# Gates' transposes and their copy placed at the end of stage A's programs

## The chip, the cores and the metric

The kernel runs on one core of one Trainium2 chip. The metric is device time of one execution in microseconds (us), taken as the median of several runs. A span is the time from the first to the last instruction of the one execution that the profiler recorded.

## The reference, cut to what matters

The input is 8192 tokens (128 sequences of 64) of 256 numbers, and a condition per sequence. Attention comes first, and then a mixture of eight experts, in which each expert picks the 1024 tokens with the highest gate:

```python
h = _ln(x, ln1_g, ln1_b) + silu(t) @ W_ada.T + b_ada
q, k, v = split(h @ Wqkv.T);  q, k = _ln(q), _ln(k)          # 16 heads of 64
x = x + (softmax(q k^T / 8) v) @ Wout.T
tok = x.reshape(-1, 256)
gate = softmax(tok @ Wgate.T, axis=-1)                        # 8192 x 8
vals, idx = top_k(gate.T, 1024)                               # per expert
y = gelu(ln(tok[idx]) @ fc1s.T + b1s) @ fc2s.T + b2s
tok = tok.at[idx].add(y * vals)
```

## The kernel before

Stage A (attention, and the gates) walks over 64 tiles of 128 tokens. Each engine has its own program, a list of steps i = 0 to 70; a tile's work is spread over successive steps (projection one step behind, scores three, output projection five, gates six, the storing of the row seven). Steps 0 to 7 and 60 to 70 are written out, the ones between run in a loop. The steps after 64 have no projection left to do and drain the last tiles. Semaphores order the engines.

What matters of stage A here is its last two steps. In step 69, VectorE forms the gates of the last tile (63): a softmax over eight logits, written into `gates` (L550, tile 63's columns of a 128 x 4 x 128 buffer that has columns of all tiles) and into `row` (L552), which also raises `gate_done` to 64. GpSimd then works through twelve small operations of a Newton iteration (`newton`, L325) that yield `rstd`, the reciprocal standard deviation of the last rows. In step 70, VectorE waits for it (`newt_step`) and writes the normalised row (`tok_apply`, L425). SyncE waits for that row and issues its transfer to `tokx` in HBM (L294). That is the last thing that stage A issues; then all engines meet at the end of the block (L115 is the line to which the meeting is put down).

Stage B finds, for each expert, the gates to take. It needs the gates of all tiles turned, so that a partition holds one expert's gates of some tiles: TensorE transposes the four 128 x 128 blocks of `gates` into a PSUM bank (L1412), VectorE copies the bank to `seg` (L1171), and forms `high` from the upper 16-bit half of each gate (L1173). `seg` is a slice of `y`, a tile of stage B and C. Then come 15 rounds of a search (`search_round`: VectorE L1179 counts two candidates, ScalarE L1397 a third, TensorE L1416 and L1419 sum the counts over partitions, VectorE L1185 and L1189 pick the next candidates), then a list of the chosen tokens. Meanwhile SyncE loads the biases and the first expert's weights (L1093 to L1097).

Stage C runs the experts: GpSimd gathers 1024 rows by index (L1143), TensorE turns them (L1473), and the two layers of the expert follow (L1488, L1505 to L1510), with ScalarE's gelu (L1369) and splits into a high and a low part between them. GpSimd adds the results into the output (L1156).

The core of the search's beginning, before:

```python
for g in range(SEG):                                             # TensorE, L1412
    last = nc.tensor.transpose(tr_bank[0][:, g * P:(g + 1) * P], gates[:, g, :], ident)
last.then_inc(seg_full, 1)
...
nc.vector.tensor_copy(cand[:], first_cand).then_inc(cand_done, 1)          # VectorE, L1169
dve.wait_ge(seg_full, 1)
nc.vector.tensor_copy(seg, tr_bank[0][:]).then_inc(seg_done, 1)            # L1171
dve.wait_ge(seg_done, 1)
nc.vector.tensor_scalar(high, halves_of[:, :, 1], 65536.0, None, ALU.mult) # L1173
```

`tr_bank[0]` of stage B and `qkv_bank[0]` of stage A are the same bank of PSUM, bank 0. In stage A's last steps its first eight columns hold the logits.

Of the kernel before, what the change touches and what calls it, by code (L numbers as in the profile page):

```python
# [20 lines left out]
P = 128  # L21
# [7 lines left out]
BANK = 512  # L29
# [13 lines left out]
LAST_SKEW = 7  # L43
# [4 lines left out]
def need(eng, sem, value):  # L48

    if isinstance(value, int) and value <= 0:  # L50
        return
    eng.wait_ge(sem, value)


def dma_count(t, ring, slot, each=16):

    return (t - slot) * (each // ring) + each


def build(nc, x, condT, wqkvT, woutT, wadaT, cols, wgT, fc1T, b1c, fc2T, b2, consts, ids, out):  # L60
    NTOK = x.shape[0]
    NT = NTOK // P
    CAP = NTOK // E
    SEG = NT // (P // E)
    CH = CAP // P
    assert NT % UNROLL == 0 and SEG == UNROLL and SEG * P == BANK and CH == E == 8

    tokx = nc.dram_tensor("tokx", (NTOK, ROW), F32, kind="Internal").ap()
    out_rows = out.rearrange("b n d -> (b n) d")

    ctx = ExitStack()
    with ctx:
        def sb(name, shape, dt=F32, scope=ctx):
            return scope.enter_context(nc.sbuf_tensor(name, shape, dt))

        def sem(name):
            return ctx.enter_context(nc.semaphore(name))

        def sems(name, n):
            return [sem(f"{name}{k}") for k in range(n)]  # L80

        bank = [ctx.enter_context(nc.psum_tensor(f"bank{k}", [P, BANK], F32)) for k in range(5)]
        duo = ctx.enter_context(nc.psum_tensor("duo", [P, 2, BANK], F32))
        bank += [duo[:, 0, :], duo[:, 1, :], ctx.enter_context(nc.psum_tensor("bank7", [P, BANK], F32))]


        const_sb = sb("const_sb", [P, 6 * P])
        ident, same_expert, earlier, tiles_before, tile_step, tile_shift = (
            const_sb[:, k * P:(k + 1) * P] for k in range(6))
        col_sb = sb("col_sb", [P, cols.shape[1]])  # L90
        b_ada, ln1_g, ln1_b, mlp_g, mlp_b = (col_sb[:, 2 * k:2 * k + 2] for k in range(5))
        qg, qb, kg, kb = (col_sb[:, 10 + k:11 + k] for k in range(4))

        gates = sb("gates", [P, SEG, P])

        tok = sb("tok", [P, 4, D])
        row = sb("row", [P, 4, ROW])
        stored = sems("stored", 4)
        ids_sb = sb("ids_sb", [P, ids.shape[1]])

        s_const = sem("s_const")
        stage_a(nc, sb, sem, sems, ExitStack(), bank, NT, SEG, x, condT, wqkvT, woutT, wadaT, cols, wgT,
                consts, ids, tokx, out_rows, const_sb, col_sb, ids_sb, ident, b_ada, ln1_g, ln1_b,
                qg, qb, kg, kb, gates, tok, row, stored, s_const, duo)
        stage_bc(nc, sb, sem, sems, ExitStack(), bank, NT, CAP, SEG, CH, fc1T, b1c, fc2T, b2, ids_sb,
                 tokx, out_rows, ident, same_expert, earlier, tiles_before, tile_step, tile_shift, mlp_g, mlp_b,
                 gates, stored)


def stage_a(nc, sb, sem, sems, scope, bank, NT, SEG, x, condT, wqkvT, woutT, wadaT, cols, wgT, consts,  # L110
            ids, tokx, out_rows, const_sb, col_sb, ids_sb, ident, b_ada, ln1_g, ln1_b, qg, qb, kg, kb,
            gates, tok, row, stored, s_const, duo):
    NW = 3 * H * HD // BANK
    NO = PAIRS * D // (KD * BANK)
    with scope:  # L115
# [55 lines left out]
        def hid(n):  # L171
# [3 lines left out]
        qkv_bank, tr_bank = bank[0:3], bank[3:5]  # L175
# [28 lines left out]
        op_full, other_half, tok_done, gt_full, tokT_done, gate_full, gmax_done, gexp_done, ginv_done, gate_done = (  # L204
            sem(n) for n in ("op_full", "other_half", "tok_done", "gt_full", "tokT_done", "gate_full", "gmax_done",
                             "gexp_done", "ginv_done", "gate_done"))

        def live(t):

            return not isinstance(t, int) or 0 <= t < NT  # L210
# [14 lines left out]
        def over_tiles(eng, step):  # L225
            for i in range(PEEL):
                step(i, i % UNROLL)
            with nc.Fori(PEEL // UNROLL, (NT - AHEAD) // UNROLL, engines=(eng.engine,), hint_back_edge=True) as j:
                for u in range(UNROLL):
                    step(j * UNROLL + u, u)  # L230
            for i in range(NT - AHEAD, NT + LAST_SKEW):
                step(i, i % UNROLL)
# [138 lines left out]
        def _(dve):  # L371
# [48 lines left out]
            def tok_apply(i, u):  # L420
                t, r = i - 6, (u - 6) % 4
                if live(t):
                    dve.wait_ge(newt_step, NEWT_OPS * (i + LN_AHEAD + 1))
                    need(dve, stored[r], dma_count(t - 4, 4, r, 32))
                    nc.vector.tensor_scalar(row[:, r, 0:D], tok[:, r, :], tok_sum[:, r % 2, 1:2],  # L425
                                            rstd[:, (u - 1) % 2, LN2:NS], ALU.add, ALU.mult).then_inc(row_done, 1)

            def ln_apply(i, u):
                t, r = i + LN_AHEAD, (u + LN_AHEAD) % 4
                if live(t):  # L430
                    dve.wait_ge(newt_step, NEWT_OPS * (t + 1))
                    need(dve, xt_full, t - 1)
                    nc.vector.tensor_scalar(xn[:, r % 2, :], xs[:, r, :], ln_sum[:, r % 2, 1:2],
                                            rstd[:, (u - 1) % 2, LN1:LN2], ALU.add, ALU.mult).then_inc(xn_done, 1)
# [18 lines left out]
            def step(i, u):  # L453
# [56 lines left out]
                def low_o(b):  # L510
                    t, r = i - 4, (u - 4) % 2
                    if live(t):
                        seq = slice(b * SEQ, (b + 1) * SEQ)
                        dve.wait_ge(ohi_done, 2 * t + b + 1)
                        need(dve, op_full, t - 1)
                        nc.vector.tensor_tensor(o_lo[:, r, :, seq], duo[:, b, :].rearrange("p (c n) -> p c n", n=SEQ),
                                                o_hi[:, r, :, seq].bitcast(F32), ALU.subtract).then_inc(olo_done, 1)
# [37 lines left out]
                        low_weights(n)  # L555
                if not (isinstance(i, int) and i == 0):
                    ln_apply(i - 1, u - 1)
                tok_apply(i - 1, u - 1)
                low_o(0)
                low_o(1)  # L560
# [50 lines left out]
            centre(2)  # L611
            ln_apply(-1, -1)
            over_tiles(dve, step)

        @block.scalar
# [139 lines left out]
        def _(pe):  # L755
            pe.wait_ge(ada_in, 32)
            pe.wait_ge(silu_done, 1)
            for o in range(KD):
                for k in range(KD):
                    last = nc.tensor.matmul(qkv_bank[o][:, 0:P], wada_sb[:, k, o * P:(o + 1) * P], cond_sb[:, k, :],  # L760
                                            start=k == 0, stop=k == KD - 1)
# [205 lines left out]
                project(i, u)  # L967

            over_tiles(pe, step)


def stage_bc(nc, sb, sem, sems, scope, bank, NT, CAP, SEG, CH, fc1T, b1c, fc2T, b2, ids_sb, tokx,
             out_rows, ident, same_expert, earlier, tiles_before, tile_step, tile_shift, mlp_g, mlp_b, gates,
             stored):
    ROUNDS = BITS // 2
    HI_ROUNDS = (BITS - 16) // 2
    CANDS = 3
# [10 lines left out]
    with scope:  # L988
        def a(name, shape, dt=F32):
            return sb(name, shape, dt, scope)  # L990
# [44 lines left out]
        y = a("y", [P, 4, BANK])  # L1035
# [2 lines left out]
        res = a("res", [P, SLOTS, D])  # L1038


        high, low, offset, seg = (y[:, k, :] for k in range(4))
        over, level, chosen = high, low, seg
        level_n, rank = gT[:, 0, :], gT[:, 1, :]
        marks, vote_mark = res[:, 0:4, :].rearrange("p (k s) d -> p k (s d)", s=2), gT[:, 1, :]
# [1 line left out]
        tr_bank, fc1_bank, fc2_bank = bank[0:2], bank[2:4], bank[4:6]  # L1046
# [3 lines left out]

        b2_in, f1_in, f2_in = (sem(n) for n in ("b2_in", "f1_in", "f2_in"))
        b1_in = sems("b1_in", 2)
        seg_full, seg_done, high_done, low_done, offset_done, cand_done, count_done, vote_done, total_full = (
            sem(n) for n in ("seg_full", "seg_done", "high_done", "low_done", "offset_done", "cand_done",
                             "count_done", "vote_done", "total_full"))
        base_done, picked = sem("base_done"), sem("picked")
        marks_done, before_full, before_done, scan_done, fits_done, chosen_done, lane_full, lane_done = (
# [109 lines left out]
        def _(dve):  # L1167
            halves_of = seg.bitcast(U16).rearrange("p (c h) -> p c h", h=2)
            nc.vector.tensor_copy(cand[:], first_cand).then_inc(cand_done, 1)  # L1169
            dve.wait_ge(seg_full, 1)  # L1170
            nc.vector.tensor_copy(seg, tr_bank[0][:]).then_inc(seg_done, 1)  # L1171
            dve.wait_ge(seg_done, 1)
            nc.vector.tensor_scalar(high, halves_of[:, :, 1], 65536.0, None, ALU.mult).then_inc(high_done, 1)  # L1173
            dve.wait_ge(high_done, 1)

# [232 lines left out]
        @block.tensor  # L1408
        def _(pe):

            for g in range(SEG):
                last = nc.tensor.transpose(tr_bank[0][:, g * P:(g + 1) * P], gates[:, g, :], ident)  # L1412
            last.then_inc(seg_full, 1)
            for n in range(ROUNDS):
                need(pe, picked, n)
                nc.tensor.matmul(vote_bank[:, 0:CANDS], same_expert, votes_fix, start=True, stop=False)  # L1416
# [10 lines left out]
            for g in range(SEG):  # L1427
                last = nc.tensor.transpose(tr_bank[1][:, g * P:(g + 1) * P], chosen[:, g * P:(g + 1) * P], ident)
            last.then_inc(lane_full, 1)
            pe.wait_ge(lane_done, 1)  # L1430
            for q in range(EP):
                last = nc.tensor.transpose(tr_bank[0][:, q * P:(q + 1) * P], chosenT[:, q, :], ident)
            last.then_inc(tile_full, 1)
            pe.wait_ge(tiles_done, 1)
            for k, lhsT in enumerate((tiles_before, tile_shift)):
                last = nc.tensor.matmul(sel_bank[:, 4 + k * EP:4 + (k + 1) * EP], lhsT, tiles_n[:], start=True, stop=True)
# [160 lines left out]
```

## Time and profile before

| what | value |
|---|---|
| median of 3 runs | 1623.47 us (1622.97 to 1624.35) |
| the profiled execution's own time | 1623.61 us |
| its span | 1621.5 us |
| TensorE busy | 1524.8 us (94%) |
| VectorE busy | 1279.7 us (79%) |
| ScalarE busy | 1072.7 us (66%) |
| GpSimd busy | 950.8 us (59%) |
| mean granted TensorE clock | 0.968 |

Busy times are shares of the whole span and average over stages with different limits. A time in the trace counts from the first instruction. The granted clock is 1.00 at TensorE's full clock and 0.50 at half of it. Stage A ends near 1160 us, the search and the lists of tokens end near 1220 us, and the experts take the rest.

### The profile page before, as it was taken

How to read it: one execution, taken by the hardware profiler on the slowest of the kernel's cores; microseconds unless marked ns; L12 is line 12 of the kernel's file. 1: busy time of each engine (PE TensorE's matmuls, PEld its weight loads, DVE VectorE, ACT ScalarE, POOL GpSimd, SP SyncE). 2: the span in 40 equal slices, each digit the busy share in tenths (PEclk: the TensorE clock that was granted, in tenths of full speed). 3: DMA queues.
4: the chain of work that ended last, by engine and by line, in shares of the span. 5: the costliest groups of instructions: out<-in, count | busy, mean ns of one | idle time of the engine just before them, and what ended most of it. 6: DMA issues, size and time to landing. Idle time of an engine off the chain costs nothing. (4 is left out here: it accounts for less than half of the span.)

```text
span 1621.5 us, 46564 instructions
## 1 busy us (share of the span) xinstructions
PE 1524.8 (94%) x15704; PEld 1278.1 (79%) x15705; DVE 1279.7 (79%) x2956; ACT 1072.7 (66%) x2315; POOL 950.8 (59%) x1585
## 2 busy tenths in 40 slices
PE   4999999999999999999999999998536999999997
PEld 3788888888888888888888888886435888888886
DVE  7989999999999998998989989887475555555543
ACT  3677677776776776776776777776325556766553
POOL 5765655656656556556566556555114687777773
PEclk9999999999999999999999999999657999999999
DMA  4001100101001001001001011011201344334432
GB/s 164 24 12 31 37 26 29 36 26 34 31 26 39 26 26 39 26 26 39 26 30 36 26 30 35 25 30 31 104 26 61 72 105 99 94 71 97 89 50 27
DMA packets 56616, 75.52 MB, mean 47 GB/s; under 512 B 8160, under 2 KB 50272, under 8 KB 54496
## 3 DMA queue, kind: packets, MB, share of 16 engines
q1 hardware_dynamic: 44256, 57.55, 10.9%
q0 software_dynamic: 12288, 17.05, 6.3%
q8 instruction: 40, 0.66, 0.2%
q14 instruction: 32, 0.26, 0.1%
HBM read 49.14 MB, written 25.43 MB: 46 GB/s over the span
## 5 line engine op out<-in xcount | busy, mean ns | idle before, releaser
L348 POOL TENSOR_TENSOR prob<-prob,p_inv 128x512 f32<-128x512 f32 x128 | 135.3, 1058 | 379.9 <-DVE p_inv L508 379.9
L790 PE MATMUL bank<-w_hi,h_hi 128*128 128x512 f32 x768 | 328.9, 428 | 5.9 <-DVE raw L471 3.7
L790 PE MATMUL bank<-w_hi,h_lo 128*128 128x512 f32 x768 | 306.1, 399 | 0.0
L790 PE MATMUL bank<-w_lo,h_hi 128*128 128x512 f32 x768 | 306.0, 398 | 0.0
L360 POOL TENSOR_TENSOR raw<-raw,rstd 128x512 f32<-128x512 f32 x256 | 263.2, 1058 | 5.0
L661 ACT ACTIVATE sq<-raw 128x512 f32<-128x512 f32 x256 | 156.1, 626 | 118.4 <-DVE raw L471 110.6
L863 PE MATMUL bank<-wo_both,o_hi 128*128 128x512 f32 x512 | 192.1, 408 | 0.0
L680 ACT COPY pT<-bank 64x256 f32<-64x256 f32 x512 | 186.7, 365 | 7.4 <-PE bank L846 1.1
L479 DVE TENSOR_REDUCE ss<-sq 128x8 f32<-128x512 f32 x256 | 167.2, 674 | 12.1 <-ACT sq L661 11.0
L790 PEld LDWEIGHTS bank<-w_hi,h_hi 128*128 128x128 f32 x768 | 145.9, 190 | 36.2 <-POOL w_lo L308 4.1
L790 PEld LDWEIGHTS bank<-w_hi,h_lo 128*128 128x128 f32 x768 | 145.5, 189 | 34.6
L471 DVE COPY raw<-bank 128x512 f32<-128x512 f32 x256 | 168.4, 679 | 2.7 <-PE bank L790 2.7
L790 PEld LDWEIGHTS bank<-w_lo,h_hi 128*128 128x128 f32 x768 | 146.4, 191 | 24.1
L1282 DVE TENSOR_TENSOR y_lo<-y,y_hi 128x512 fp32r<-128x512 f32 x128 | 88.5, 701 | 85.7 <-ACT y_hi L1374 85.7
L1369 ACT ACTIVATE y<-bank,b_sb 128x512 f32<-128x512 f32 x128 | 87.8, 686 | 80.5 <-PE bank L1488 47.2
L624 ACT ACTIVATE ln_junk<-xs,ln_sum 128x256 f32<-128x256 f32 x64 | 32.6, 509 | 159.7 <-DVE ln_sum L409 159.7
L846 PE MATMUL bank<-const_sb,raw 128*128 128x128 f32 x1024 | 135.4, 275 | 0.5 <-ACT pT L680 0.4
L846 PEld LDWEIGHTS bank<-const_sb,raw 128*128 128x128 f32 x1024 | 119.7, 146 | 11.0 <-issue 1.2
L861 PE MATMUL bank<-wo_both,o_lo 128*128 128x256 f32 x448 | 126.7, 283 | 0.0
L1156 POOL DMA_INDIRECT out_x<-res,idx x64 | 105.0, 1641 | 13.9 <-issue 9.2
L863 PEld LDWEIGHTS bank<-wo_both,o_hi 128*128 128x128 f32 x512 | 97.6, 191 | 16.8
L1488 PE MATMUL bank<-gT_hi,f_hi 128*128 128x512 f32 x256 | 104.3, 407 | 2.6 <-DVE gT_lo L1273 1.9
(172 smaller groups left out, 3777.3 us busy)
## 6 DMA issues: line engine op xcount, KB each, us to landing
tokx<-row SPq DMA_DIRECT2D x64, 132.0 KB, 1.8
xs<-in_x SPq DMA_DIRECT2D x64, 128.0 KB, 2.1
xr<-in_x SPq DMA_DIRECT2D x64, 128.0 KB, 2.2
out_x<-tok SPq DMA_DIRECT2D x64, 128.0 KB, 2.0
f_raw<-in_fc1T SPq DMA_DIRECT2D x8, 1024.0 KB
f_raw<-in_fc2T SPq DMA_DIRECT2D x8, 1024.0 KB, 4.8
raw<-in_wqkvT SPq DMA_DIRECT2D x4, 512.0 KB, 5.8
v_sb<-in_wqkvT SPq DMA_DIRECT2D x2, 512.0 KB, 7.8
```

Source lines behind the costliest of these rows:

```text
L348: nc.gpsimd.tensor_tensor(part, part, p_inv[:, half, :].unsqueeze(2).broadcast_to((P, HB, SEQ)), ALU.mult).then_inc(prob_done, 1)
L360: nc.gpsimd.tensor_tensor(view, view, scale, ALU.mult).then_inc(qkn_done, 1)
L471: nc.vector.tensor_copy(raw[:, r, b * BANK:(b + 1) * BANK], qkv_bank[b % 3][:]).then_inc(raw_done, 1)
L479: nc.vector.reduce_sum(ss[:, b * HB:(b + 1) * HB], sq[:, b % 2, :].rearrange("p (h d) -> p h d", d=HD), axis=AX.X).then_inc(red_done, 1)
L661: nc.scalar.activation(sq[:, b % 2, :], raw[:, r, b * BANK:(b + 1) * BANK], ACT.Square).then_inc(sq_done, 1)
L680: last = nc.scalar.copy(pT[b * SEQ:(b + 1) * SEQ, half * 4:half * 4 + 4, j, :], src[j * HD:(j + 1) * HD, :, b * SEQ:(b + 1) * SEQ])
L790: last = nc.tensor.matmul(qkv_bank[b % 3][:], hh[:, r, k, :], ww[:, k, cut], start=n == 0, stop=n == 3 * KD - 1)
L846: last = nc.tensor.transpose(tr_bank[k % 2][:, c * P:(c + 1) * P], src[:, c * P:(c + 1) * P], ident)
L861: nc.tensor.matmul(op_bank[:, 0:D], o_lo[:, r, c, :], wo_both[:, c, 0, :], start=False, stop=False)
L863: last = nc.tensor.matmul(op_bank[:], o_hi[:, r, c, :], both, start=c == 0, stop=c == PAIRS - 1)
L1156: nc.gpsimd.indirect_dma_start(out_rows, bass.IndirectOffsetOnAxis(ap=idx[:, r, c:c + 1], axis=0), res[:, c % SLOTS, :], None, compute_op= ...
L1488: last = nc.tensor.matmul(fc1_bank[n % 2][:], w[:, cut], g[:, unit, k, :], start=i == 0, stop=i == 3 * KD - 1)
```

## The change

The four transposes and the copy move from the start of stage B to the end of stage A's programs. TensorE, after its last step, waits for `gate_done` of all 64 tiles and transposes the four blocks of `gates` into bank 0. VectorE, in its last step and ahead of the last `tok_apply`, waits for them and copies the bank into `seg_keep`, a new tile of 128 x 512 fp32 that is allocated ahead of all tiles of the stages (just behind `gates`) and lives through both. Stage B's `seg` is now `seg_keep`; `y` keeps its size. VectorE's wait for the copy ahead of L1173 is gone.

```diff
         gates = sb("gates", [P, SEG, P])
+        seg_keep = sb("seg_keep", [P, BANK])
+        seg_full, seg_done = sem("seg_full"), sem("seg_done")
...
                 if not (isinstance(i, int) and i == 0):
                     ln_apply(i - 1, u - 1)
+                if isinstance(i, int) and i == NT + LAST_SKEW - 1:
+                    dve.wait_ge(seg_full, 1)
+                    nc.vector.tensor_copy(seg_keep[:], qkv_bank[0][:]).then_inc(seg_done, 1)
                 tok_apply(i - 1, u - 1)
...
             over_tiles(pe, step)
+            pe.wait_ge(gate_done, NT)
+            for g in range(SEG):
+                last = nc.tensor.transpose(qkv_bank[0][:, g * P:(g + 1) * P], gates[:, g, :], ident)
+            last.then_inc(seg_full, 1)
...
-        high, low, offset, seg = (y[:, k, :] for k in range(4))
+        high, low, offset = (y[:, k, :] for k in range(3))
+        seg = seg_keep[:]
...
             nc.vector.tensor_copy(cand[:], first_cand).then_inc(cand_done, 1)
-            dve.wait_ge(seg_full, 1)
-            nc.vector.tensor_copy(seg, tr_bank[0][:]).then_inc(seg_done, 1)
-            dve.wait_ge(seg_done, 1)
             nc.vector.tensor_scalar(high, halves_of[:, :, 1], 65536.0, None, ALU.mult).then_inc(high_done, 1)
...
-            for g in range(SEG):
-                last = nc.tensor.transpose(tr_bank[0][:, g * P:(g + 1) * P], gates[:, g, :], ident)
-            last.then_inc(seg_full, 1)
             for n in range(ROUNDS):
```

## Rows read from the trace of the kernel before

**Rows 1.** The page: 40 equal slices of the span, busy tenths and TensorE's granted clock.

```profile
PE   4999999999999999999999999998536999999997
...
PEclk9999999999999999999999999999657999999999
```

**Rows 2.** The chain of waits, 1140 to 1168 us: start, length, what.

```profile
1159.97 0.04 issue
1160.02 1.10 PE bank L1412 x4
...
1161.14 0.70 DVE y L1171
...
1161.87 0.44 DVE y L1173
...
1162.33 1.43 DVE res L1179 x4
...
1164.89 1.43 DVE res L1179 x4
```

**Rows 3.** Timeline, 1148 to 1166 us: start, length, engine, line, what [idle before].

```profile
1155.97 0.23 DVE L552 TENSOR_SCALAR row<-g_exp,g_inv 128x8 f32<-128x8 f32 x1
...
1158.52 0.19 POOL L325 TENSOR_TENSOR rstd<-rstd,newt 128x1 f32<-128x1 f32 x1
1158.75 0.41 DVE L425 TENSOR_SCALAR row<-tok,tok_sum,rstd 128x256 f32<-128x256 f32 x1 [2.24 <-POOL rstd L325]
1159.23 0.33 SPq L294 DMA_DIRECT2D tokx<-row  x1
...
1160.02 0.17 DVE L1169 COPY cand<-ids_sb 128x4 f32<-128x4 f32 x1 [0.86 <-PEq L115]
1160.02 1.09 PE L1412 MATMUL bank<-const_sb,gates 128*128 128x128 f32 x4 [5.02 <-PEq L115]
...
1163.67 0.16 DVE L1181 TENSOR_TENSOR base<-cand,ids_sb 128x4 f32<-128x4 f32 x1
1163.75 0.42 DVE L1183 CAST y<-y 128x512 f32<-128x512 uint16 x1
```

**Rows 4.** Groups of instructions, 613.6 to 614.95 us, in stage A's loop.

```profile
L360 POOL TENSOR_TENSOR raw<-raw,rstd 128x512 f32<-128x512 f32 x2 | 2.1, 1066 | 0.0
L471 DVE COPY raw<-bank 128x512 f32<-128x512 f32 x2 | 1.3, 675 | 0.0
```

**Rows 5.** One line's instructions, the whole span: ns least/median/most, first and last start.

```profile
L360 POOL TENSOR_TENSOR raw<-raw,rstd x256: 1036/1046/1177, 44.1 to 1115.4; 128x512 f32<-128x512 f32 x128
...
L471 DVE COPY raw<-bank x256: 672/678/693, 32.8 to 1103.1; 128x512 f32<-128x512 f32 x128
```

**Rows 6.** DMA busy tenths of the 40 slices of 1159 to 1200 us.

```profile
DMA  0426778899994100000000000000000000000000
```

**Rows 7.** Timeline, 1194 to 1250 us: the first use of an expert's weights.

```profile
1201.71 2.16 ACT L1335 CAST f_hi<-f_raw 128x512 fp32r<-128x512 f32 x4
```

**Rows 8.** Chain of waits, 1228 to 1250 us.

```profile
1231.62 5.46 PE bank L1488 x12
...
1240.69 0.70 ACT y L1369
```

**Rows 9.** Stretches: length, PE, PEld, DVE, ACT, POOL busy (x count), PEclk, DMA, GB/s.

```profile
1134.50:1135.00 0.50, 0.11 (x1) 0.11 (x2) 0.47 (x2) 0.00 (x0) 0.34 (x3) 0.93 0.80 231
...
1141.50:1142.00 0.50, 0.50 (x4) 0.40 (x3) 0.00 (x0) 0.00 (x0) 0.38 (x2) 0.75 0.00 0
...
1148.00:1149.00 1.00, 1.00 (x7) 0.85 (x7) 0.71 (x5) 0.36 (x2) 0.31 (x2) 0.79 0.00 0
...
1152.00:1153.00 1.00, 0.51 (x3) 0.18 (x1) 0.42 (x1) 0.00 (x0) 0.00 (x0) 1.00 0.00 0
...
1155.00:1156.00 1.00, 0.00 (x0) 0.00 (x0) 0.75 (x6) 0.36 (x2) 0.35 (x2) 0.70 0.00 0
...
1237.00:1238.00 1.00, 1.00 (x19) 0.96 (x19) 0.00 (x0) 0.86 (x2) 0.00 (x0) 0.84 0.00 0
```

More of the change, by code:

```diff
@@ L103, in build @@
                 consts, ids, tokx, out_rows, const_sb, col_sb, ids_sb, ident, b_ada, ln1_g, ln1_b,
-                qg, qb, kg, kb, gates, tok, row, stored, s_const, duo)
+                qg, qb, kg, kb, gates, tok, row, stored, s_const, duo, seg_keep, seg_full, seg_done)
         stage_bc(nc, sb, sem, sems, ExitStack(), bank, NT, CAP, SEG, CH, fc1T, b1c, fc2T, b2, ids_sb,
                  tokx, out_rows, ident, same_expert, earlier, tiles_before, tile_step, tile_shift, mlp_g, mlp_b,
-                 gates, stored)
+                 gates, stored, seg_keep)
 def stage_a(nc, sb, sem, sems, scope, bank, NT, SEG, x, condT, wqkvT, woutT, wadaT, cols, wgT, consts,
             ids, tokx, out_rows, const_sb, col_sb, ids_sb, ident, b_ada, ln1_g, ln1_b, qg, qb, kg, kb,
-            gates, tok, row, stored, s_const, duo):
+            gates, tok, row, stored, s_const, duo, seg_keep, seg_full, seg_done):
     NW = 3 * H * HD // BANK
@@ L969, in _ @@
             over_tiles(pe, step)
+            pe.wait_ge(gate_done, NT)
+            for g in range(SEG):
+                last = nc.tensor.transpose(qkv_bank[0][:, g * P:(g + 1) * P], gates[:, g, :], ident)
+            last.then_inc(seg_full, 1)
 def stage_bc(nc, sb, sem, sems, scope, bank, NT, CAP, SEG, CH, fc1T, b1c, fc2T, b2, ids_sb, tokx,
              out_rows, ident, same_expert, earlier, tiles_before, tile_step, tile_shift, mlp_g, mlp_b, gates,
-             stored):
+             stored, seg_keep):
     ROUNDS = BITS // 2
@@ L1052, in stage_bc @@
         b1_in = sems("b1_in", 2)
-        seg_full, seg_done, high_done, low_done, offset_done, cand_done, count_done, vote_done, total_full = (
-            sem(n) for n in ("seg_full", "seg_done", "high_done", "low_done", "offset_done", "cand_done",
+        high_done, low_done, offset_done, cand_done, count_done, vote_done, total_full = (
+            sem(n) for n in ("high_done", "low_done", "offset_done", "cand_done",
                              "count_done", "vote_done", "total_full"))
```

## The prediction

> **What bounds the kernel now.** I read the page first. TensorE's slices are full but for three places: the first, slices 29 to 31 (1135 to 1257 us), and the last [rows 1]. The change lies in the second of them, and there the granted clock falls too. So the price of the change is read from that stretch alone, not from busy shares of the span.
>
> The chain of waits between 1140 and 1168 us comes next. Its pieces follow one another without a gap: all engines are released at 1159.97, TensorE transposes for 1.10 us, VectorE copies for 0.70, forms `high` for 0.44, and the first count starts at 1162.33 [rows 2]. In this stretch TensorE and VectorE take turns and nothing runs beside the four transposes or the copy; each microsecond of either is one of the kernel.
>
> The timeline tells what ends stage A. GpSimd's last Newton operation ends at 1158.52 + 0.19 = 1158.71; the last row starts at 1158.75, VectorE having waited 2.24 us for it; its transfer is issued at 1159.23 and done issuing at 1159.56; then comes the release [rows 3]. So stage A ends when the Newton steps end, and VectorE waits through most of them; TensorE has by then been idle for most of the 5.02 us ahead of L1412 [rows 3]. That is the place into which the change puts its work.
>
> **What it removes.** Today L1173 starts at 1161.87 [rows 2]. After the change nothing stands between it and L1169, which starts at 1160.02 [rows 3]. How soon a 512-element operation follows a four-element one that it needn't wait for is seen a little later: L1183 starts 1163.75 - 1163.67 = 0.08 us behind L1181 [rows 3]. So L1173 would start at 1160.02 + 0.08 = 1160.10, which is 1161.87 - 1160.10 = 1.77 us earlier. From the other side, if it had to see L1169 finished (0.17) and then be let go (0.04, the gap in the chain at the release [rows 2]), it would start at 1160.23: 1.64 us. I take 1.77, since no wait is written between the two. ScalarE's count and TensorE's first product of the vote are no later than that: both engines are free from the release on.
>
> **What it adds, and what covers it.** The gates of tile 63 are complete when L552 ends, 1155.97 + 0.23 = 1156.20. With 0.04 us from one engine to the next [rows 2], TensorE can start at 1156.24. The clock at 1156.2 is already at its lower level (it fell at about 1155.4: the stretch from 1155 shows 0.70, that is 0.40 us at full and the rest at half) [rows 9], the level at which the four transposes took 1.10 us. So they end at 1157.34. The copy starts 0.04 later and takes 0.70: to 1158.08. The row's operation L425 stands behind the copy on VectorE, but could not start before 1158.75 anyway. The cover is 1158.75 - 1158.08 = 0.67 us. Behind L425 waits SyncE's L294, and behind that the release of all engines: whatever the copy is later than 1158.75 is paid in full. TensorE has nothing queued behind its transposes but the meeting, to which it comes at 1157.4, ahead of SyncE's 1159.56. The moved step issues no transfer and passes none: SyncE's and GpSimd's queues are as before. The cost is 0, and above the 0.67 us of cover one for one.
>
> There is one thing on which this cover rests, as GpSimd works beside the copy. In stage A's loop, the same copy (PSUM to SBUF, 128x512) runs beside GpSimd's multiplications: two copies of 675 ns beside two multiplications of 1066 [rows 4], where over the whole span copies take 672 to 693 and multiplications 1036 to 1177 [rows 5]. Neither side waits for the other by anything like the other's length. The Trainium skill (SBUF — State Buffer, Who interferes with whom) says that a VectorE copy in a two-port mode takes the port pair that VectorE shares with GpSimd for the whole instruction, and that GpSimd stands still meanwhile; by that, if this copy were one of them, the Newton steps would stop beside it. The Trainium skill (VectorE: DVE Perf Modes, Why PSUM operands drop a tier) says that such a mode needs both SBUF read ports and that a PSUM operand excludes it; by that the copy stops nothing, and the trace agrees, with its 1066 ns beside copies.
>
> **What carries on to the end.** The 15 rounds follow the first by semaphores, and so do the lists and the gathers. What doesn't move with them is the loading that SyncE starts at the release: it has ended by 1159 + 14 x 1.025 = 1173.4 (the 14th slice is the last that is busy) [rows 6], and the first expert's weights are first used at 1201.71 [rows 7], after the change at 1199.94. That is 26 us after they came. So the whole chain moves by 1.77 us up to the first expert's products at 1231.62 [rows 8].
>
> There the granted clock comes in. The products start at the lower level, and it rises at about 1237.32 (0.84 in the stretch from 1237) [rows 9], 5.70 us after the first. If that distance stays, all that follows moves by 1.77 too. Other rises of this trace bound the distance: TensorE, at work, was at the lower level from 1148.58 (0.79) to 1152.0, 3.42 us, and from 1134.93 (0.93) to 1141.75 (0.75), 6.82 us [rows 9]. At half the clock, products lose half of the time. So the rise could give (5.70 - 3.42) / 2 = 1.14 us more or take (6.82 - 5.70) / 2 = 0.56. The chain is on TensorE until 1240.69 [rows 8], so both are possible. I take no change, the value between them that the profiled execution itself has.
>
> **Sum.** Removed 1.77, added 0, the clock 0: the span goes from 1621.5 to 1619.7, and the execution's own 1623.61 (2.1 us around the span, which the change leaves alone) to 1621.84. The median of the runs is 0.14 us below the profiled execution, so that median becomes 1623.47 - 1.77 = **1621.7 us**, 0.11% less. What a measurement of this kernel can tell from no change is about 0.2%, here 3.25 us: by that measure the forecast is no change. With the bounds it is 1623.47 - 1.77 - 1.14 = 1620.56 to 1623.47 - 1.64 + 0.56 = 1622.39.
>
> **Rivals.**
>
> *The copy holds back the last row.* If GpSimd stands still beside it, the Newton steps that are left stop for its 0.70 us, the last row starts at 1159.45, and the gain is 1.77 - 0.70 = 1.07: 1622.4. If TensorE starts its transposes late for a reason that no row shows, what goes beyond 0.67 us is lost, and at 2.44 us the gain is gone: 1623.5. For it: VectorE's queue is in order, and the copy stands ahead of the row. Against it: copies and multiplications side by side in the loop [rows 4, 5], and a TensorE that has nothing else to do at 1156. The Trainium skill's rule of the shared pair (SBUF — State Buffer, Who interferes with whom) would be the cause of the first of these two cases.
>
> *The clock.* Cheapest and dearest rise are in the bounds above: 1620.6 and, with the 1.77, 1622.3. A gain over 3.25 us lies beyond both together. The Trainium skill (TensorE: Matmul & The Clock Gate, What's actually happening) has it that the monitor behind the clock runs freely and doesn't start with the kernel, so that the rise falls differently in each run; the three distances above differ, as that has it.
>
> *Slower.* `seg_keep` lies ahead of all tiles of the stages, so each of them gets another address, 2 KB further per partition. If one engine's operations in the loop were slower at the new places, 64 tiles would pay. From (1.77 + 3.25) / 64 = 0.078 us a tile on, the kernel is slower by over 0.2%: 1626.7. For it: the GpSimd multiplications differ by up to 141 ns among themselves [rows 5]. Against it: the copies of L471, which write eight different places, all lie within 21 ns, and a tile's path is mostly TensorE's.
>
> *It does nothing*, since the meeting waits for TensorE: no, SyncE's last issue ends 2.2 us behind the new transposes; that would need the first rival.
>
> **Chances.** The forecast with its bounds, 1620.5 to 1622.4: 0.74. The last row held back: 0.05 by GpSimd's standing still (1622.4), 0.10 by a late TensorE (1622.4 to 1623.5). Slower loop, 1624 and above: 0.05 (nearly all of it above 0.2%, where it would be noticed). More than the bounds: 0.06, of which 0.05 above 0.2%, since a gain of 3.25 has no source but addresses and clock together. That gives faster 0.05, same 0.90, slower 0.05. The range is 1620.4 to 1623.4: it takes in the forecast's bounds and nearly all of the first rival, and leaves out slightly more than 1 in 10.
>
> **What would show it.** Right: transposes of `gates` near 1156.3 and a copy into `seg_keep` that ends before 1158.1; L425, L294 and the release at the times of before (counted from L552's end, 2.55 us to L425); L1173 0.08 us behind L1169; the first count at 1162.33 - 1159.97 - 1.77 = 0.59 us behind the release. Rounds still 1164.89 - 1162.33 = 2.56 us apart [rows 2]. Wrong: a copy that ends past GpSimd's last Newton step, Newton steps that stop beside the copy, a rise of the clock at another distance than 5.7 us from the first L1488, or longer multiplications in stage A's loop.

## The result and the profile after

The changed kernel takes 1620.14 us (median of 13 runs, 1618.07 to 1621.65). Before, over as many runs, it is 1622.60 (1620.29 to 1624.56), so the median of the three runs known at the prediction, 1623.47, lay 0.87 us high. The ratio is 0.9985, with an interval of 0.9978 to 0.9992: 2.5 us less, by the interval between 1.3 and 3.6. That is less than the 0.2% below which the prediction speaks of no change, though the interval leaves out 1. 1620.14 lies 0.26 below the range.

The page of the changed kernel: TensorE's busy tenths and its clock in 40 slices are those of [rows 1].

```profile
span 1618.3 us, 46565 instructions
...
PE   4999999999999999999999999998536999999997
...
PEclk9999999999999999999999999999657999999999
```

The chain of waits of the changed kernel, 1140 to 1168 us, corresponds to [rows 2]. The release is followed by the candidates (L1179), the upper halves (L1180) and the first count (L1186); the transposes and the copy are gone from it.

```profile
1159.17 0.04 issue
1159.21 0.17 DVE cand L1179
1159.38 0.34 DVE y L1180
...
1159.74 1.43 DVE res L1186 x4
...
1162.31 1.43 DVE res L1186 x4
```

The timeline of the changed kernel, 1146 to 1167 us, corresponds to [rows 3]. The transposes (L977) start 0.06 us behind the end of the gates (1155.15 + 0.22 = 1155.37), the copy (L562) ends at 1157.27, GpSimd's last Newton operation at 1157.90, and the last row starts at 1157.93. The line of that row names a transfer, `out_x<-tok`, as what it waited for. By the program the row's wait counts the transfers of tile 59, and this one is tile 63's, issued at 1156.14, which only landed 1.8 us later, as the row was starting. What the row waited for is the Newton operation, which ended 0.03 us ahead of it (before 0.04).

```profile
1155.15 0.22 DVE L554 TENSOR_SCALAR row<-g_exp,g_inv 128x8 f32<-128x8 f32 x1
...
1155.43 1.11 PE L977 MATMUL bank<-const_sb,gates 128*128 128x128 f32 x4 [1.25 <-DVE row L554]
...
1156.58 0.69 DVE L562 COPY seg_keep<-bank 128x512 f32<-128x512 f32 x1 [0.89 <-PE bank L977]
...
1157.71 0.19 POOL L327 TENSOR_TENSOR rstd<-rstd,newt 128x1 f32<-128x1 f32 x1
1157.93 0.41 DVE L427 TENSOR_SCALAR row<-tok,tok_sum,rstd 128x256 f32<-128x256 f32 x1 [0.66 <-DMA out_x<-tok]
1158.42 0.33 SPq L296 DMA_DIRECT2D tokx<-row  x1
...
1159.29 0.42 DVE L1180 TENSOR_SCALAR y<-seg_keep 128x512 f32<-128x512 uint16 x1
```

Last row, transfer and release stand to the end of the gates as before: 2.56 us to the row (before 1158.75 - 1156.20 = 2.55). The first count starts 0.58 us behind the release (SyncE's next issue, 1159.16) instead of 2.36.

The two spans differ by 1621.5 - 1618.3 = 3.2 us. They can be divided at three events that both traces have: the release, the first count and the experts' first product. The release lies 0.81 us earlier, which is stage A's scatter (its gates end 0.83 earlier, ahead of anything that the change moves); from there to the first count 1.78 are saved; from that to the experts' first product 0.06 (69.29 against 69.23); from that to the end 0.55 (389.88 against 389.33). The last part fits the granted clock. In the changed kernel the clock fell at 1155.06 and rose at 1233.56, by these stretches, and the first product starts at 1228.97: 4.59 us at the lower level where [rows 9] had 5.70. Half of the 1.11 us between them is 0.55.

```profile
1155.00:1155.50 0.50, 0.07 (x1) 0.07 (x2) 0.49 (x3) 0.00 (x0) 0.38 (x2) 0.56 0.00 0
...
1233.50:1234.00 0.50, 0.50 (x6) 0.23 (x5) 0.50 (x1) 0.00 (x0) 0.00 (x0) 0.94 0.00 0
```

### The profile page after: what moved, and what is told of

Its sections match the earlier page's. It is cut to its first block and busy times, and to the rows that moved or that the text cites. A ratio compares the mean times of both kernels' runs of the same rounds, so it can differ in the third digit from the quotient of the medians.

```text
span 1618.3 us, 46565 instructions
## 1 busy us (share of the span) xinstructions
PE 1525.8 (94%) x15705; PEld 1278.2 (79%) x15705; DVE 1279.7 (79%) x2956; ACT 1072.8 (66%) x2315; POOL 950.5 (59%) x1585
## 3 DMA queue, kind: packets, MB, share of 16 engines
q1 hardware_dynamic: 44256, 57.55, 10.9%
## 5 line engine op out<-in xcount | busy, mean ns | idle before, releaser
L350 POOL TENSOR_TENSOR prob<-prob,p_inv 128x512 f32<-128x512 f32 x128 | 135.2, 1057 | 379.3 <-DVE p_inv L510 379.3
L362 POOL TENSOR_TENSOR raw<-raw,rstd 128x512 f32<-128x512 f32 x256 | 263.0, 1058 | 5.0
```

Source lines behind the costliest of these rows:

```text
L350: nc.gpsimd.tensor_tensor(part, part, p_inv[:, half, :].unsqueeze(2).broadcast_to((P, HB, SEQ)), ALU.mult).then_inc(prob_done, 1)
L362: nc.gpsimd.tensor_tensor(view, view, scale, ALU.mult).then_inc(qkn_done, 1)
```

## The experiments

The expectations speak of three theories. Theory A: the change is worth the 1.77 us of the chain, and the rest of the 2.5 is scatter. Theory B: it is worth 2.5, as the new tile's addresses or the moved work make something else shorter. Theory C: it is worth 2.5, as the earlier first product also shortens what the experts do at the lower clock.

One table first, with the same events in the trace of each kernel, and the ratio to the kernel before with its interval (times in us). "Gates end" is the end of VectorE's operation that completes the last tile's gates; "to first product" is from the first count to the experts' first product, "rise" from that product to the clock's rise, "end" from that product to the end of the span.

| kernel | gates end | release to first count | to first product | rise | end | ratio |
|---|---|---|---|---|---|---|
| before | 1156.20 | 2.36 | 69.29 | 5.71 | 389.88 | |
| changed | 1155.37 | 0.58 | 69.23 | 4.59 | 389.33 | 0.9985 (0.9978 to 0.9992) |
| c_before | 1154.38 | 2.36 | 69.25 | 5.36 | 389.63 | 1.0001 (0.9992 to 1.001) |
| c_after | 1155.22 | 0.58 | 69.29 | 3.45 | 388.73 | 0.9987 (0.9978 to 0.9996) |
| again_after | 1156.09 | 0.58 | 69.23 | 4.68 | 389.42 | 0.9989 (0.998 to 0.9998) |
| tile_only | 1157.11 | 2.35 | 69.32 | 6.04 | 390.14 | 1.0004 (0.9995 to 1.0013) |
| turn_only | 1154.88 | 1.31 | 69.32 | 3.03 | 388.91 | 0.9987 (0.9978 to 0.9996) |
| copy_behind | 1154.87 | 0.58 | 69.31 | 3.85 | 389.19 | 0.9981 (0.9971 to 0.9991) |
| sbuf_copy | 1157.47 | 0.58 | 69.25 | 3.86 | 389.47 | 0.9984 (0.9975 to 0.9994) |
| six_more_b | 1155.36 | 14.16 | 69.57 | 3.51 | 389.12 | 1.0067 (1.005 to 1.0084) |
| six_more_a | 1157.19 | 0.57 | 69.23 | 5.99 | 390.35 | 1.005 (1.0031 to 1.0069) |
| late_3 | 1155.16 | 1.58 | 69.50 | 3.22 | 388.95 | 0.9991 (0.9982 to 1.0) |
| late_6 | 1153.82 | 2.59 | 69.23 | 4.70 | 390.18 | 1.0006 (0.9996 to 1.0015) |
| high_early | 1156.58 | 0.14 | 69.21 | 4.17 | 389.18 | 0.9989 (0.998 to 0.9998) |
| warm_30 | 1156.14 | 0.58 | 69.15 | 3.88 | 389.12 | 0.9981 (0.9972 to 0.999) |
| warm_all | 1159.01 | 0.14 | 73.19 | 3.66 | 388.88 | 1.0007 (0.9998 to 1.0016) |
| warm_45 | 1157.41 | 0.58 | 68.87 | none | 387.77 | 0.9965 (0.9954 to 0.9976) |
| early_warm | 1155.63 | 0.15 | 68.82 | none | 387.71 | 0.9974 (0.9964 to 0.9984) |

The gates end up to 5 us apart, and between 1153.82 and 1157.47 without warm_all; that is stage A's own scatter, as nothing ahead of that point is changed but addresses. The two middle columns repeat within 0.4 us wherever nothing was done to them.

**The kernel before, unchanged.**

> The kernel before, unchanged, as a measure of the scatter. Theory A (the change is worth the 1.77 us of the chain, and what the first comparison showed beyond it is scatter of the executions, for the most part of the granted clock): ratio 1.000 with an interval of about 0.0006 to either side; in the trace the release of all engines lies elsewhere than at 1159.97 us by up to 1 us, and the granted clock rises at another distance than 5.70 us from the first product of the experts. Theory B (the change is worth about 2.5 us, the part beyond 1.77 being an effect of the new tile's place or of the moved work on later stages): the same ratio, and a release within 0.2 us of 1159.97.

Ratio 1.0001; the release was at 1158.16, 1.8 us from the first trace's, so Theory B's "within 0.2" fell, and the scatter is larger than Theory A's "up to 1 us" too. The clock's rise, 5.36 us behind the first product at 1229.77, in c_before's stretch:

```profile
1235.00:1235.50 0.50, 0.50 (x13) 0.48 (x13) 0.00 (x0) 0.24 (x1) 0.00 (x0) 0.87 0.00 0
```

**The changed kernel again, twice.**

> The changed kernel once more. Theory A: 1.8 us less than before, ratio 0.9989 with 0.0006 to either side; first count 0.57 us behind the release, last row 0.66 us behind the copy's end; distance of the clock's rise from the first product other than in the first trace. Theory B: 2.5 us less, ratio 0.9985.

> The changed kernel for the third time. Theory A: ratio 0.9989. Theory C: 0.9985, and the clock rises 78.5 us after its last fall, less than 4.7 us behind the first product.

The same first count, 0.58 behind the release, and row 0.66 behind the copy's end in the first trace of it. Ratios 0.9987 and 0.9989: with 0.9985, a mean of 0.9987, 2.1 us. All three intervals hold 1.78 us (0.9989) as well as 2.5 (0.9985). The times alone don't part Theory A from B. In again_after the clock rose 78.5 us behind its fall and 4.68 behind the first product, as Theory C had it.

**The tile alone.**

```diff
         gates = sb("gates", [P, SEG, P])
+        seg_keep = sb("seg_keep", [P, BANK])
```

> The kernel before, with the new tile of 2 KB per partition allocated at the change's place and used by nobody, so that all later tiles have the change's addresses. Theory A: ratio 1.000 within 0.0006, durations of the loop's groups as before within 1 ns. Theory B, in its form with addresses: 0.7 us less, ratio 0.9996, with some group of the loop shorter; the rival of the prediction that speaks of a slower loop would have it above 1.

1.0004: no gain, and no loss that can be told from 0. GpSimd's multiplications take 1057 ns in the mean, before 1058; VectorE's copies in the loop 681 in the median, before 678, but c_before, at the old addresses, has 681 as well. No slowing of the loop by new addresses can be seen, and the 0.2% of that rival lie outside the interval; it falls.

**The transposes alone.**

```diff
+            dve.wait_ge(seg_full, 1)
+            nc.vector.tensor_copy(seg, tr_bank[0][:]).then_inc(seg_done, 1)
+            dve.wait_ge(seg_done, 1)
             nc.vector.tensor_scalar(high, halves_of[:, :, 1], ...
```

(and the copy taken out of stage A)

> One part of the change alone: the transposes at the end of stage A, the copy still at the start of stage B. Theory A: the first count starts about 1.3 us behind the release (before 2.36, after the change 0.57), gain 1.0 us, ratio 0.9994. Theory B: as the tile and the moved transposes are the change's, 1.0 + 0.7 = 1.7 us, ratio 0.9990.

The timeline of VectorE in turn_only, with the release at 1158.66: the copy follows the candidates by 0.07 us and the first count is 1.31 behind the release, as expected.

```profile
1158.71 0.17 DVE L1176 COPY cand<-ids_sb 128x4 f32<-128x4 f32 x1 [0.86 <-PEq L117]
1158.78 0.69 DVE L1178 COPY seg_keep<-bank 128x512 f32<-128x512 f32 x1
1159.50 0.43 DVE L1180 TENSOR_SCALAR y<-seg_keep 128x512 f32<-128x512 uint16 x1
1159.97 0.75 DVE L1186 TENSOR_SCALAR_CACHE_REDUCE res<-y,cand 128x512 f32<-128x512 f32 x1
```

So of the 1.78 us, 1.05 are the transposes' and 0.73 the copy's. The ratio, 0.9987, is better than 1.05 us would make it (0.9994), but its interval holds that too; its clock rose 3.03 us behind the first product, earliest of all.

**The copy behind the last row.**

```diff
-                <the wait and the copy>
                 tok_apply(i - 1, u - 1)
+                <the wait and the copy>
```

> The changed kernel with the copy behind the last row on VectorE instead of ahead of it. If VectorE's arrival is then what releases all engines: last row 2.55 us behind the end of the gates as before, the copy ends 1.1 us behind the row's start, the release comes up to 0.3 us later than the 1.23 us behind the row's start seen so far, and the gain is 1.5 us, ratio 0.9991. If SyncE's issue of the last transfer still ends later in effect: release at 1.23, gain 1.8. Against Theory B, for which the order on VectorE doesn't matter: 2.5 us either way.

```profile
1157.42 0.41 DVE L427 TENSOR_SCALAR row<-tok,tok_sum,rstd 128x256 f32<-128x256 f32 x1 [2.24 <-POOL rstd L327]
1157.75 0.69 DVE L563 COPY seg_keep<-bank 128x512 f32<-128x512 f32 x1
```

The copy ends 1.02 us behind the row's start, and the release comes at 1158.72, 1.30 behind it instead of 1.23. It costs 0.07 us in the trace, between the two cases expected. The ratio, 0.9981 (3.1 us less), is better than either case; its interval reaches from Theory B's 2.5 us to the edge of 0.9991, so it can't show 0.07 us.

**A copy from SBUF beside the Newton steps.**

```diff
                     nc.vector.tensor_copy(seg_keep[:], qkv_bank[0][:]).then_inc(seg_done, 1)
+                    dve.wait_ge(seg_done, 1)
+                    nc.vector.tensor_copy(seg_twice[:], seg_keep[:])
```

> The changed kernel with a second copy, from the new tile to another SBUF tile, between the first copy and the last row; the result is used by nobody. It is to end 0.2 us ahead of GpSimd's last Newton step, so that VectorE's own queue costs nothing. If an SBUF to SBUF copy keeps GpSimd from its operations (the rival with the shared ports): Newton steps stop for up to 0.42 us, the last row starts 2.9 us behind the end of the gates. If not: 2.55 as before, and the time is the changed kernel's. In time 0.4 us can't be told from 0, so the trace decides.

VectorE and then GpSimd in the timeline of sbuf_copy:

```profile
1158.67 0.69 DVE L563 COPY seg_keep<-bank 128x512 f32<-128x512 f32 x1 [0.89 <-PE bank L980]
1159.40 0.43 DVE L565 COPY seg_twice<-seg_keep 128x512 f32<-128x512 f32 x1
1160.18 0.41 DVE L428 TENSOR_SCALAR row<-tok,tok_sum,rstd 128x256 f32<-128x256 f32 x1 [0.35 <-POOL rstd L328]
```

```profile
1158.99 0.19 POOL L328 TENSOR_TENSOR newt<-rstd 128x1 f32<-128x1 f32 x1
1159.26 0.19 POOL L328 TENSOR_TENSOR newt<-newt,nhalf 128x1 f32<-128x1 f32 x1
1159.53 0.34 POOL L328 TENSOR_TENSOR newt<-newt,three_halves 128x1 f32<-128x1 f32 x1
1159.95 0.19 POOL L328 TENSOR_TENSOR rstd<-rstd,newt 128x1 f32<-128x1 f32 x1
```

Beside the copy from PSUM the Newton operations keep their 0.19 us and 0.27 spacing. Beside the copy from SBUF (1159.40 to 1159.83) one takes 0.34 and ends 0.04 behind the copy: it was held, and the last row starts 2.71 us behind the end of the gates instead of 2.55. So GpSimd's standing still is real for a copy from SBUF (one operation, in one trace), and not for the change's. The Trainium skill (SBUF — State Buffer, Who interferes with whom) has GpSimd stand still beside a VectorE copy in a two-port mode; by that, if this copy of 0.43 us (0.69 from PSUM) ran in such a mode, the trace agrees, with 0.15 us here.

**Six more rounds of transposes and copy**, at the old place and at the new one.

```diff
+            for more in range(7):
+                need(pe, seg_done, more)
                 <the four transposes>; last.then_inc(seg_full, 1)
...
+            for more in range(7):
+                dve.wait_ge(seg_full, more + 1)
                 <the copy>.then_inc(seg_done, 1)
+                dve.wait_ge(seg_done, more + 1)
```

> The kernel before, with the four transposes and the copy done seven times in turn instead of once, at their old place. Theory A (each microsecond there is one of the kernel): six rounds of 1.10 + 0.02 + 0.70 + 0.04 = 1.86 us, 11.2 us more, ratio 1.0069; first count 13.5 us behind the release. A rival for which part of it is absorbed later (weights or gathers that are waited for): less in time than in the trace's distance. If the clock rises through the added transposes, up to 0.55 us a round less.

> The changed kernel, with the transposes and the copy done seven times in turn at their new place. Theory A: the first pair is covered but for nothing, 0.65 us of the second too, and then each microsecond holds back the last row: 6 x 1.86 - 0.65 = 10.5 us over the changed kernel, 8.7 over before, ratio 1.0054; last row 13.1 us behind the end of the gates, first count still 0.58 behind the release. Theory B: 0.7 us less than that.

VectorE in the timeline of six_more_b, the first two copies and the first count:

```profile
1160.32 0.69 DVE L1172 COPY y<-bank 128x512 f32<-128x512 f32 x1 [0.96 <-PE bank L1415]
1162.29 0.69 DVE L1172 COPY y<-bank 128x512 f32<-128x512 f32 x1 [1.28 <-PE bank L1415]
...
1173.31 0.75 DVE L1180 TENSOR_SCALAR_CACHE_REDUCE res<-y,cand 128x512 f32<-128x512 f32 x1
```

And in that of six_more_a, the last copy, the last row and the first count:

```profile
1170.20 0.69 DVE L563 COPY seg_keep<-bank 128x512 f32<-128x512 f32 x1 [1.27 <-PE bank L981]
1170.92 0.41 DVE L427 TENSOR_SCALAR row<-tok,tok_sum,rstd 128x256 f32<-128x256 f32 x1
...
1172.92 0.74 DVE L1190 TENSOR_SCALAR_CACHE_REDUCE res<-y,cand 128x512 f32<-128x512 f32 x1
```

A round takes 1.97 us (expected 1.86). At the old place six of them put the first count 11.8 us further behind the release, and the kernel takes 0.67%, 10.9 us more (by the interval 8.1 to 13.6). At the new place the last row starts 13.73 behind the end of the gates, 11.2 us late: the six rounds less 0.66 us of cover. Less the 1.78 that the change saves, that is 9.4 over the kernel before; it takes 0.50%, 8.1 us more (5.0 to 11.2). With four runs each, the intervals are 3 us to either side; within them both places are on the path one for one, once the new place's cover is used up.

**The start of the search given back, in two sizes.**

```diff
+            for k in range(1, 4):
+                nc.vector.tensor_copy(y[:, k, :], seg)
             nc.vector.tensor_scalar(high, halves_of[:, :, 1], ...
```

> The changed kernel, with three copies of 128x512 on VectorE ahead of the forming of the upper halves, whose results nobody uses: about 1.05 us of delay at the start of the search, and nothing else. Theory A (1.77 us, and the rest scatter): 1.05 us of the gain go, ratio 0.9995 where the changed kernel has 0.9989; the clock's rise lies at no particular distance from the first product. Theory C (the change brings the first product of the experts 1.78 us forward, and as the clock rises at its own times, which in the traces so far is 81.9 us after its last fall in the kernels with the old start and 78.5 us in those with the new one, the stretch at the lower clock becomes shorter as well): the delay pushes the rise back to 81.9 us after the fall and to over 6 us behind the first product, and costs 1.05 + 0.45 x 2.4 = 2.1 us, so that ratio becomes 0.9997.

> The changed kernel with six copies of 128x512 ahead of the upper halves instead of three, results used by nobody: 2.0 us of delay (the three gave 1.00), a little more than the 1.78 that the change takes away. Theory C: the first product lies as far behind the clock's last fall as in the kernels with the old start, so the rise goes back to 81.9 us after the fall, 5.3 us behind the first product, 389.7 us pass from the first product to the end, and the time is that of before, ratio 1.0000. If the surplus over 1.78 us were due to anything else in the change (the moved work, the new tile), it would stay: 0.9997, the rise at 78.5, 389.1 us to the end.

Three copies delayed the count by 1.00 us, six by 2.01. Of Theory C's expectation the rise failed twice: it came 78.5 us behind the clock's fall in both, 3.22 and 4.70 behind the first product. In late_6 the fall itself had come 1.79 us behind the end of the gates, in the other traces before it, so the fall is no fixed point to count from. The ratios, 0.9991 and 1.0006, follow the delay: with 2.01 us the change's whole gain is gone. The interval of the second (0.9996 on) leaves little more than its edge for 0.9997, a surplus that stays with the moved work or the tile.

**Candidates and upper halves ahead of the release.**

```diff
                 tok_apply(i - 1, u - 1)
+                if isinstance(i, int) and i == NT + LAST_SKEW - 1:
+                    nc.vector.tensor_copy(cand[:], first_cand).then_inc(cand_done, 1)
+                    dve.wait_ge(seg_done, 1)
+                    <high_keep from the upper halves of seg_keep>.then_inc(high_done, 1)
```

> The changed kernel, with the first candidates and the upper halves formed in stage A too, on VectorE behind the last row, where GpSimd has ended. First count 0.05 us behind the release instead of 0.58. Theory A: 0.53 us less than the changed kernel, ratio to before 0.9986. Theory C: the rise stays 78.5 us after the fall, so the first product is 0.53 us further from it, and of the 0.53 us only 0.3 are seen.

The first count came 0.14 us behind the release (expected 0.05), 0.44 better; the release at 1.22 behind the row, as ever. In time nothing of it can be seen.

**Work for TensorE ahead of the first product.**

```diff
             lists(0, 0, 0)
+            for _ in range(30):                      # 38 in warm_45 and early_warm
+                <a 128x512 product into a free bank>
             transposes(0, 0, 0)
+            <7 such products, in warm_45 and early_warm>
```

> The changed kernel, with 30 products of 128x512 on TensorE, whose result nobody uses, while it waits for the first gather. It leaves the chain up to the first product alone. Theory C: the clock is at its higher level when the first products start, the stretch at the lower level behind them (3 to 5.7 us so far) is gone, and at 0.45 us saved for each microsecond of it the time falls by another 1.5 us: ratio to before 0.9976. If the low clock behind the first product is not on the path (Theory A, where it is scatter from somewhere else): the time of the changed kernel, 0.9989, or more if the added products hold up the first rows' turning.

> The three together: early candidates and upper halves, the 30 products during the first gather, and four such products in each of the 15 rounds of the search, while TensorE waits for the counts. The clock should rise within the first rounds; from then on the two products of a round that are on the path, 0.60 us, should take about half, and the transposes behind the search too: 4 to 6 us less beyond the single steps, ratio about 0.994. If the added products come late to an end in a round, they hold back the vote by what they overrun: 0.3 us a round as long as the clock is at the lower level.

> The changed kernel with 38 products of 128x512 during the first gather and 7 more behind the first rows' transposes, results used by nobody: with 30 the clock rose, but fell again at 1226.7 us, 2.1 us after the last of them and ahead of the experts' first product. Theory C: with work up to the first product the clock is high there, and the 3.8 us at the lower level go, at 0.45 us each: 387.4 us from the first product to the end, 1.7 us less than the changed kernel, ratio to before 0.9974. If the low clock there isn't on the path: 389.1 us and 0.9985.

> The same 45 products, with the first candidates and upper halves formed in stage A as in the run with these alone, where the first count started 0.44 us sooner behind the release. Theory C: 0.44 us less than with the 45 products alone, ratio 0.9971, the best of all; first count 0.14 behind the release, 387.4 from the first product to the end.

warm_all and early_warm also have high_early's edit, and warm_all has four such products in each round of the search, on a tile that GpSimd sets to zero.

In warm_30 the products ran from 1216.03 to 1224.59, the clock rose at 1219.91, and TensorE was idle for 1.98 us ahead of the transposes. Two stretches of it show that the clock fell again at 1226.74 and rose at 1233.56, 3.88 us behind the first product, so Theory C's gain failed to come; 0.9981 can't be told from the changed kernel's ratios.

```profile
1226.50:1227.00 0.50, 0.42 (x3) 0.46 (x4) 0.00 (x0) 0.00 (x0) 0.50 (x1) 0.74 0.68 203
1233.50:1234.00 0.50, 0.50 (x3) 0.40 (x3) 0.00 (x0) 0.50 (x1) 0.00 (x0) 0.94 0.06 16
```

In warm_45 TensorE's timeline has work up to the first product (1230.63), and the clock stays high: the first products follow at 0.23 to 0.31 us instead of 0.43.

```profile
1217.26 10.41 PE L1532 MATMUL bank<-rank_bf,step_bf 128*128 128x512 bf16 x37
1227.78 1.07 PE L1477 MATMUL bank<-const_sb,rows 128*128 128x128 f32 x8
1228.68 1.67 PE L1535 MATMUL bank<-rank_bf,step_bf 128*128 128x512 bf16 x7
1230.63 0.47 PE L1492 MATMUL bank<-gT_hi,f_hi 128*128 128x512 f32 x1 [0.28 <-DVE gT_lo L1280]
1230.94 0.40 PE L1492 MATMUL bank<-gT_hi,f_lo 128*128 128x512 f32 x1
```

From first product to end it takes 387.77 us, 1.39 less than the mean of the changed kernel's three traces (389.16), and 0.38 go ahead of it (68.87 against 69.25). Counted from the three traces with the old start, the parts come to 4.3 us (1.78, 0.42 and 2.11). The ratio is 0.9965, 5.7 us less than before (3.9 to 7.5), and its interval lies below that of the changed kernel measured beside it (again_after). early_warm was to be the best of all at 0.9971; it has 0.9974, 4.2 us less than before, and its interval overlaps those of warm_45 and of the changed kernel, so that its further 0.44 us stand in the trace alone. In warm_all, of which 0.994 was expected, four products a round made each round longer and the clock stayed at the lower level through the search (it rose at 1226.13, during the 30 products, and fell again at 1232.95). The kernel takes 1.0007. One round of TensorE's timeline shows it: four products that take 1.87 us together, and behind them the sum that the vote waits for.

```profile
1166.17 0.59 PE L1430 MATMUL bank<-ids_sb,const_sb 128*128 128x3 f32 x2 [0.26 <-DVE pass_mark L1201]
1166.62 1.87 PE L1432 MATMUL bank<-res 128*128 128x512 bf16 x4
1168.28 0.43 PE L1435 MATMUL bank<-count,const_sb 128*128 128x3 f32 x2
```

First count to first product took 73.19 us there, 4 more than elsewhere.

## Why the prediction was wrong, point by point

- **What ends stage A, and the cover.** Right: the copy ended at 1157.27, 0.66 us ahead of the last row (forecast 0.67), row and release were where they had been, and with more work than the cover holds the last row was late by the rest.
- **What is removed.** Right: 1.78 us in each trace (forecast 1.77), of which 1.05 for the transposes and 0.73 for the copy; L1180 starts 0.08 us behind L1179. That nothing ran beside the transposes or the copy is not quite so: before, TensorE's first product of the vote (L1416) ran from 1160.90 to 1161.33. It is not on the chain, and the sum doesn't use it.
- **The shared ports.** Right that the copy from PSUM stops nothing.
- **The chain carries the gain to the first product.** Right: 69.23 to 69.29 us against 69.25 to 69.32.
- **The base of the sum failed, and with it the range.** "That median becomes 1623.47 - 1.77" took three runs for the kernel before. Over 13 runs it is 1622.60; in four later sets of 19 to 33 runs it is 1622.58 to 1623.63. 0.87 of the 1.56 us by which 1620.14 lies below 1621.7 are this. From 1622.60 the same sum gives 1620.83, and a range moved along by 0.87 would have held the result. The range had nothing for the scatter of the kernel itself: two traces of the kernel before put the end of the gates 1.8 us apart (1156.20 and 1154.38).
- **"The clock 0" was mis-sized, as far as these traces go.** The prediction named a rise at another distance than 5.7 us as a sign of being wrong, and in the trace of the result it was 4.59. The rise came 5.36 to 6.04 us behind the first product in three traces with the old start, 3.45 to 4.68 in three of the changed kernel, and first product to end took 389.88 and 389.16 us in the mean: 0.72 us less. In all 16 traces that have a rise there, the end moves by 0.45 us for each microsecond of it (correlation 0.89), and taking the stretch away took 1.39 from the changed kernel. The forecast had such a gain among its bounds (1.14) and set it to 0. The other 0.69 of the miss is of this size.

Not settled is whether that 0.72 belongs to the change. Three traces to a side are few; the ratios 0.9985, 0.9987 and 0.9989 allow 1.78 as well as 2.5 us; and late_6 and late_3 did not put the rise back where Theory C had it. The other traces don't sort by the place of the work either: six_more_b, with the old place, has 3.51 us from first product to rise, and six_more_a, with the new one, 5.99. The granted clock of the single executions is 0.9686 in the mean of 35 of the changed kernel and 0.9680 in 123 of the kernel before; 0.0006 of 1620 us, at half the clock, is 2.0 us less at the lower level, give or take 1.4. The first product's coming 1.78 us sooner makes up for that by itself; with a rise 1.46 us nearer as well it would be 3.2. That leans to scatter and rules out neither. So the stretch at the lower clock is shown to be on the path, and that the earlier start shortens it each time is not shown.

## What to carry to other kernels

Where the last engine of a stage waits for a short chain on another one, serial work of the next stage fits into that wait, if its inputs are ready and its result outlives the stage; count the cover from the end of its inputs to the operation queued behind it, and take what exceeds it as lost. Before forecasting a change of 0.1%, take the scatter of the kernel itself into the range: cut the trace at a few events and see which parts repeat and which don't. TensorE's idle time ahead of its first large products cost as much here as the change gained (1.77 us in the trace), and work that lasted up to those products kept its clock in both runs that had it.

## What the runs showed of the hardware that was not expected

The clock of TensorE, raised by 30 added products, fell again 2.15 us behind the last of them, after 1.98 us without work and with transposes under way, and the experts' first products ran at the lower level as before; in the two runs with work up to the first product it stayed. And a VectorE copy of 128x512 from SBUF to SBUF held a GpSimd operation on one element per partition until about the copy's end (0.34 instead of 0.19 us), while the copy of the same size from PSUM, longer by 0.26 us, held none.
